# Row-grouped spread and bias matmuls, strided sums of squares, and x with four weights staged as f32 and cast by GpSimd, in an eight-core attention and feed-forward kernel

## The edit

- A spread matmul used a 128-row weight of which 16 rows were not zero. Now the expert weights are copied into four 32-row groups (wts4, wfm on 128 partitions), and four spreads run as four 32-row matmuls at row offsets 0, 32, 64, 96, each into its own bank. The eight bias matmuls of the output groups are treated in the same way.
- The rotation has four banks (3 to 6); mean and mean square share bank 7. Spreads come at two places of the first half of the hidden layer instead of eight, projections between them, and output groups alternate with the second half of the hidden layer.
- The seven VectorE adds of the squares become two reductions over a strided view.
- x, U, WOT, R1T and WQ come as 32 plain f32 pieces of 128x2048 through a ring of six staging buffers; GpSimd casts each piece to bf16. bf16 x has three buffers instead of four. The fold of the bias uses 32-column groups.

```diff
+def _pieces():
+    order = []
+    for t in range(NT):
+        order += [("x", t, 0), ("x", t, 1)]
+        if 3 <= t < 7:
+            order.append(("U", t - 3))
+    order += [("WOT", q) for q in range(4)]
+    order += [("R1T", q) for q in range(2)]
+    order += [("WQ", q) for q in range(4)]
+    order += [("R1T", q) for q in range(2, 4)]
+    return {p: i for i, p in enumerate(order)}
...
-SPREAD_AT = [(0,), (1, 2), (3,), (4,), (5,), (6,), (7,), ()]
+SPREAD_AT = {0: 0, 3: 1}
+PROJ_AT = [(), (0,), (1, 2), (), (3,), (4, 5), (6, 7), ()]
...
+    stage = [ap_.bitcast(F32)[:, h * 2048:(h + 1) * 2048] for ap_ in (AvFI, AhF, AhI) for h in range(2)]
...
-        e.wait_ge(S["ld_WQ"], 16)
-        e.wait_ge(S["ld_R1T"], 16)
+        cast("WQ", 3)
...
         def v_bank(g):
-            if g >= 3:
-                e.wait_ge(S["v_ev"], g - 2)
-            return 3 + g % 3
+            if g >= 4:
+                e.wait_ge(S["v_ev"], g - 3)
+            return 3 + g % 4
...
-        def spread(s, kc):
-            k = v_bank(vslot(s, "wr", kc))
-            e.matmul(bank[k], rch(Eselb, kc, 128), wfm, start=True, stop=True).then_inc(S["v_mm"], 1)
+        def spread(s, i):
+            for j in range(4):
+                k = v_bank(vslot(s, "wr", 4 * i + j))
+                e.matmul(bank[k], Eselb[32 * j:32 * j + 32, i * 128:(i + 1) * 128], wfm[32 * j:32 * j + 32, :],
+                         start=True, stop=True, tile_position=(32 * j, 0)).then_inc(S["v_mm"], 1)
+
+        def out_bias(s, i):
+            for j in range(4):
+                k = v_bank(vslot(s, "out", 4 * i + j))
+                e.matmul(bank[k], bO[32 * j:32 * j + 32, i * 128:(i + 1) * 128], wfm[32 * j:32 * j + 32, :],
+                         start=True, stop=False, tile_position=(32 * j, 0))
...
-            e.matmul(bank[k], bO[:, dc * 128:(dc + 1) * 128], wfm, start=True, stop=False)
...
             for jc in range(NCH):
                 if s >= 1:
+                    if jc % 4 == 0:
+                        out_bias(s - 1, jc // 4)
+                    out_group(s - 1, jc)
                 h_group(s, 1, jc)
...
+        def add_squares(s, half):
+            e.wait_ge(S["sq"], NCH * (s + 1))
+            e.wait_ge(S["ln"], s)
+            part = slice(half * 256, (half + 1) * 256)
+            e.reduce_sum(varb[:, part], yn[s % 2].rearrange("p (c t) -> p t c", c=NCH)[:, part, :],
+                         AX.X).then_inc(S["sumS"], 1)
...
     def sync_program(e):
+        def stage_in(src, *piece):
+            n = PIECE[piece]
+            if n >= 6:
+                e.wait_ge(S["st_cast"], n - 5)
+            e.dma_start(out=stage[n % 6], in_=src).then_inc(S[f"st_in{n % 6}"], 16)
...
     def gpsimd_program(e):
+        def stage_out(dst, *piece):
+            n = PIECE[piece]
+            e.wait_ge(S[f"st_in{n % 6}"], 16 * (n // 6 + 1))
+            e.tensor_copy(dst, stage[n % 6]).then_inc(S["st_cast"], 1)
+
+        def x_cast(t):
+            if t >= 3:
+                e.wait_ge(S["a_qkv"], 3 * (t - 2))
+                e.wait_ge(S["a_sq"], 2 * (t - 2))
+            for h in range(2):
+                stage_out(x16[t % 3][:, h * 2048:(h + 1) * 2048], "x", t, h)
```

More of the change, by code:

```diff
@@ L28, in _pack_cm, with _pack_halves @@
         m.reshape(r // 128, 128, c).transpose(1, 0, 2).reshape(128, -1))
+def _pack_halves(m):
+    p = _pack_cm(m).reshape(128, NCH, 2, 512)
+    return np.ascontiguousarray(p.transpose(0, 2, 1, 3).reshape(128, -1))
 def _tiles(xb):
@@ L52, in _host_prep @@
     w["U"] = _pack_cm(u)
-    w["bT"] = _pack_cm(np.concatenate([g["L0_ffn_b_fwd"].T, g["L0_ffn_b_inv"].T], axis=1))
+    bt = np.zeros((D, 32), dtype=np.float32)
+    bt[:, 0:16] = np.concatenate([g["L0_ffn_b_fwd"].T, g["L0_ffn_b_inv"].T], axis=1)
+    w["bT"] = _pack_cm(bt)
     r2t = _pack_cm(np.ascontiguousarray(g["L0_ffn_router_w2"].T)).reshape(128, NCH, KEXP)
@@ L71, in _host_prep @@
     w["alpha"] = np.ascontiguousarray(np.repeat(alpha, 128).reshape(128, 1))
-    w["alpha16"] = np.concatenate([np.ones(8, np.float32), np.repeat(alpha, 8)]).reshape(16, 1)
+    al = np.zeros((4, 32, 1), dtype=np.float32)
+    al[:, 0:8] = 1.0
+    al[:, 8:16] = alpha
+    w["alpha16"] = al.reshape(128, 1)
     w["ident"] = np.eye(128, dtype=np.float32)
@@ L106, in _vorder @@
         for k in range(NCH):
-            if s >= 1:
-                order += [(s - 1, "wr", w) for w in SPREAD_AT[k]]
+            if s >= 1 and k in SPREAD_AT:
+                order += [(s - 1, "wr", 4 * SPREAD_AT[k] + j) for j in range(4)]
             if s + 1 < NT:
-                order.append((s + 1, "proj", k))
+                order += [(s + 1, "proj", p) for p in PROJ_AT[k]]
         if s >= 1:
@@ L114, in _vorder @@
             order += [(s, "yw", k), (s, "xv", k)]
-            if s + 1 == NT and k >= 4:
-                order += [(s, "wr", 2 * (k - 4)), (s, "wr", 2 * (k - 4) + 1)]
+            if s + 1 == NT and k in (5, 7):
+                order += [(s, "wr", 2 * (k - 5) + j) for j in range(4)]
     order += [(NT - 1, "out", k) for k in range(NCH)]
@@ L163, in build_program @@
     selS = sb("selS", [128, 16], F32)
-    Eselb = sb("Eselb", [128, NCH * 128], BF16)
-    bO = sb("bO", [128, D], BF16)
+    Eselb = sb("Eselb", [128, 256], BF16)
+    bO = sb("bO", [128, 256], BF16)
     wfm = sb("wfm", [128, TILE], BF16)
@@ L200, in build_program @@
     wts = sb("wts", [128, 64], BF16)
+    wts4 = sb("wts4", [128, 512], BF16)
     SBUF_TOP = 229344
@@ L223, in build_program @@
     Cb = at("Cb", [128, NCH * KR], BF16, 48 * KB)
[L225 to L232, removed]
+    stage = [ap_.bitcast(F32)[:, h * 2048:(h + 1) * 2048] for ap_ in (AvFI, AhF, AhI) for h in range(2)]
+    x16 = [at(f"x16_{i}", [128, NCH * TILE], BF16, (48 + 8 * i) * KB) for i in range(3)]
+    xsq = at("xsq", [128, NCH * TILE], BF16, 72 * KB)
+    wqf = at("wqf", [128, NCH * 384], F32, 32 * KB)
+    wqc = at("wqc", [128, NCH * 384], BF16, 80 * KB)
+    qk = [at(f"qk{i}", [128, 2 * TILE], BF16, (86 + 2 * i) * KB) for i in range(2)]
+    trs = [at(f"trs{i}", [128, 1024], BF16, (90 + 2 * i) * KB) for i in range(2)]
+    nsqj = at("nsqj", [128, TILE], BF16, 94 * KB)
+    ssb = [ssb0, at("ssb1", [128, TILE], F32, 95 * KB)]
     woutb = at("woutb", [128, D], BF16, 48 * KB)
@@ L277, in column_sums, with cast @@
             i.then_inc(done, 1)
+        def cast(*piece):
+            e.wait_ge(S["st_cast"], PIECE[piece] + 1)
         def a_stats(t):
             b0 = 2 * (t % 2)
-            e.wait_ge(S[f"x_in{t % 4}"], 16 * (t // 4 + 1))
             if t >= 2:
                 e.wait_ge(S["a_var"], t - 1)
-            column_sums(b0, negid, x16[t % 4], S["a_negm"])
-            e.wait_ge(S["a_sq"], t + 1)
-            column_sums(b0 + 1, invd, xsq, S["a_msq"])
+            for c in range(NCH):
+                if c % 4 == 0:
+                    cast("x", t, c // 4)
+                i = e.matmul(bank[b0], negid, rch(x16[t % 3], c), start=(c == 0), stop=(c == NCH - 1))
+            i.then_inc(S["a_negm"], 1)
+            for c in range(NCH):
+                if c % 4 == 0:
+                    e.wait_ge(S["a_sq"], 2 * t + c // 4 + 1)
+                i = e.matmul(bank[b0 + 1], invd, rch(xsq, c), start=(c == 0), stop=(c == NCH - 1))
+            i.then_inc(S["a_msq"], 1)
         def a_qkv(t):
@@ L339, in fold_group @@
             for c in range(NCH):
-                i = e.matmul(bank[g % 4], lhs[:, c * lw + lo:c * lw + lo + 128],
+                i = e.matmul(bank[g % 4], lhs[:, c * D + lo:c * D + lo + 128],
                              rhs[:, c * rw + ro:c * rw + ro + 512], start=(c == 0),
@@ L346, in fold_wide @@
             for k in range(k0, k1):
-                fold_group(FOLD[name] + k, lhs, D, (k // 2) * 128, rhs, D, (k % 2) * 512)
+                if name == "M":
+                    fold_group(FOLD[name] + k, lhs, (k % 8) * 128, rhs, D, (k // 8) * 512)
+                else:
+                    fold_group(FOLD[name] + k, lhs, (k % 8) * 128, rhs, 512, (k // 8) * 4096)
         def fold_narrow(name, lhs, rhs):
             for k in range(NCH):
-                fold_group(FOLD[name] + k, lhs, D, k * 128, rhs, KR, 0)
+                fold_group(FOLD[name] + k, lhs, k * 128, rhs, KR, 0)
         e.wait_ge(S["a_var"], NT)
-        e.wait_ge(S["ld_U"], 16)
-        e.wait_ge(S["ld_WOT"], 16)
+        cast("U", 3)
+        cast("WOT", 1)
         fold_wide("UO", 0, 6, Ub, WOTb)
@@ L360, in tensor_program @@
         e.transpose(bank[4][0:1, 0:128], rqk[:, 1:2], identf).then_inc(S["t_rk"], 1)
-        fold_wide("UO", 6, 10, Ub, WOTb)
+        fold_wide("UO", 6, 8, Ub, WOTb)
+        cast("WOT", 3)
+        fold_wide("UO", 8, 10, Ub, WOTb)
         e.wait_ge(S["rk_row"], 1)
@@ L368, in tensor_program @@
             for c in range(NCH):
[L369 to L372, removed]
-        e.wait_ge(S["ld_WQ"], 16)
-        e.wait_ge(S["ld_R1T"], 16)
+                for j in range(4):
```

(219 more changed lines are left out.)

58 lines of the change are left out of this document (30 added, 28 removed).

## What the kernel has to compute

```python
x = x + attn(layernorm(x))     # qkv of 8 heads x 16; softmax over the 16x16 channel products, summed over all tokens
x = x + ffn(layernorm(x))
# ffn:
Q, K = x @ W_Q.T, x @ W_K.T
invQ, invK = Q @ W_inv.T, K @ W_inv.T
# each of two branches (forward: Q, K; inverse: invQ, invK):
prod = einsum(Q_side, V) * cumsum(einsum(K_side, W), axis=tokens)      # 8 experts x rank 64
h = gelu(Q_side @ router_w1.T + router_b1)
weights = softmax(h @ router_w2.T + router_b2 + expert_bias)           # 8 experts
out = (einsum(prod * weights, U) + weights @ b) / (token + 1)
ffn = (fwd + alpha_bi * inv) @ W_O.T
```

## Baseline

| | before |
|---|---|
| time, median of 3 (us) | 937.77 (936.41 to 1083.41) |
| profiled execution: time, span of its slowest core (us) | 937.98, 936.2 |
| TensorE matmul busy | 890.8 us, 95% of the span |
| VectorE, ScalarE, GpSimd busy | 409.5, 261.5, 230.6 us |
| chain of waits, by engine | PE 90%, DMA 5%, DVE 2%, ACT 1%, issue 1% |
| one main-stage tile, 506 to 592 us | PE busy 85.4 us, DVE 46.0, ACT 20.9, POOL 36.9 |
| granted clock, 15 to 33 us, 33 to 60 us, 140 to 165 us | 0.91, 0.87, 0.86 |
| granted clock elsewhere | 1.00 |
| plain f32 load of one tile (ybuf), 2048 KB | 8.6 us from issue to landing |

### Profiler output for the unedited kernel

One profiled execution on the slowest core, in us unless ns is written; L12 is line 12 of the kernel. 1 busy time (PEld: TensorE's weight loads), 2 busy tenths in 40 slices (PEclk: granted clock), 3 DMA queues, 4 the chain that ended last, 5 costly groups with the idle time before them and its releaser, 6 DMA issues.

```text
span 936.2 us, 12385 instructions; the slowest of 8 cores (929.6 to 936.2 us)
## 1 busy us (share of the span) xinstructions
PE 890.8 (95%) x4212; PEld 403.9 (43%) x4297; DVE 409.5 (44%) x656; ACT 261.5 (28%) x389; POOL 230.6 (25%) x203
## 2 busy tenths in 40 slices
PE   2699998999999999999999999999999999999997
PEld 0244443444444344444444444444444444444443
DVE  1333322313322536726725653672672565353263
ACT  2567331331111531330412313133041231311200
POOL 1001000000000562425508225252540822520000
PEclk9799998999999999999999999999999999999999
DMA  9579999124624000130040022013004002001002
GB/s 171 87 127 138 168 212 170 23 46 78 103 60 165 1 1 0 46 135 1 1 180 1 1 90 90 1 46 135 1 1 181 1 1 91 1 1 55 36 1 90
DMA packets 10892, 64.08 MB, mean 68 GB/s; under 512 B 2512, under 2 KB 2896, under 8 KB 7248
## 3 DMA queue, kind: packets, MB, share of 16 engines
q0 software_dynamic: 3456, 27.99, 18.2%
q1 hardware_dynamic: 7376, 35.31, 10.1%
HBM read 74.50 MB, written 16.78 MB: 97 GB/s over the span
## 4 chain that ended last, share of the span: by engine, by line
PE 90%; DMA 5%; DVE 2%; ACT 1%; issue 1%; DVEq 0%; ACTq 0%; POOLq 0%
PE pb L426 23%; PE pb L460 23%; PE pb L340 17%; PE pb L474 12%; PE pb L294 4%; DMA WQb<-WQ 4%; PE pb L276 3%; DMA x<-xT 2%; PE pb L470 2%; PE pb L466 1%; PE pb L442 1%; PE pb L436 1%; ACT xsq L796 1%; PE pb L481 1%; DVE cumS L685 1%
## 5 line engine op out<-in xcount | busy, mean ns | idle before, releaser
L891 ACT ACTIVATE hsb<-pb,r1bS 128x512 bf16<-128x512 f32 x128 | 87.8, 687 | 228.5 <-PE pb L426 224.6
L460 PE MATMUL pb<-yn,R1Tb 128*128 128x512 bf16 x500 | 120.3, 379 | 2.4 <-DVE cumS L685 1.7
L426 PE MATMUL pb<-yn,AhF 128*128 128x512 bf16 x501 | 119.9, 379 | 2.0 <-DVE R1Tb L592 1.1
L474 PE MATMUL pb<-P,UO 128*128 128x512 bf16 x501 | 119.2, 379 | 0.4
L426 PE MATMUL pb<-yn,AhI 128*128 128x512 bf16 x502 | 114.0, 379 | 0.5
L1005 POOL TENSOR_TENSOR yn<-ybuf,accM 128x512 bf16<-128x512 f32 x56 | 69.0, 1270 | 156.3 <-ACT accM L911 156.3
L674 DVE TENSOR_TENSOR_SCAN cumS<-onesCol,carry,pb 128x512 f32<-128x512 f32 x56 | 71.6, 1279 | 79.6 <-PE pb L460 79.6
L460 PEld LDWEIGHTS pb<-yn,R1Tb 128*128 128x128 bf16 x512 | 49.8, 99 | 60.9 <-issue 3.1
L474 PEld LDWEIGHTS pb<-P,UO 128*128 128x128 bf16 x512 | 50.1, 98 | 60.2
L426 PEld LDWEIGHTS pb<-yn,AhF 128*128 128x128 bf16 x512 | 49.3, 98 | 61.3 <-issue 2.9
L426 PEld LDWEIGHTS pb<-yn,AhI 128*128 128x128 bf16 x512 | 49.4, 98 | 60.3 <-issue 2.0
(11 more groups left out here) (178 smaller groups left out, 943.5 us busy)
## 6 DMA issues: line engine op xcount, KB each, us to landing
ybuf<-xT SPq DMA_DIRECT2D x8, 2048.0 KB, 8.6
outT<-ybuf SPq DMA_DIRECT2D x32, 512.0 KB, 2.6
x<-xT POOLq DMA_DIRECT2D x8, 1024.0 KB, 12.2
Ub<-U POOLq DMA_DIRECT2D x1, 2048.0 KB, 22.4
WOTb<-WOT POOLq DMA_DIRECT2D x1, 2048.0 KB, 34.1
R1Tb<-R1T POOLq DMA_DIRECT2D x1, 2048.0 KB, 46.4
WQb<-WQ POOLq DMA_DIRECT2D x1, 2048.0 KB, 34.2
WINTb<-WINT POOLq DMA_DIRECT2D x1, 2048.0 KB, 21.9
```

Of the source, the lines that this page charges most:

```text
L426: i = e.matmul(bank[n % 2], w[:, c * D + jc * 128:c * D + (jc + 1) * 128], rch(yn[s % 2], c), start=(c == 0), stop=(c == NCH - 1))
L460: i = e.matmul(bank[k], w[:, c * KR + (kc % 4) * 128:c * KR + (kc % 4 + 1) * 128], rch(yn[s % 2], c), start=(c == 0), stop=(c == NCH - 1))
L474: i = e.matmul(bank[k], UO[:, kc * D + dc * 128:kc * D + (dc + 1) * 128], rch(P2, kc), start=False, stop=(kc == NCH - 1))
L891: e.activation(hsb[n % 6], bank[n % 2], AF.Gelu, bias=r1bS[:, k % 8:k % 8 + 1]).then_inc(S["gelu"], 1)
```

## Timing with the edit

Change in run time: -1.6%.

The changed kernel took 922.2 us (median of four runs, 918.4 to 924.7), the kernel before 937.5 us beside it: ratio 0.984, 95% interval 0.982 to 0.986, so 15 us faster. The forecast was 911 us. The spans of the eight cores now lie between 912.0 and 919.6 us; before, between 929.6 and 936.2 us.

What follows compares the result with a forecast made beforehand. The prediction took TensorE to bound the kernel nearly everywhere, so main-stage time is a sum of matmul slots. Its sum was 937.8 - 13 - 14 + 1 = 911 us, 8 in 10 between 894 and 929.

Steps and rivals of the forecast that it cites:

- the main stage: Spread and bias matmuls: thirty-two row groups at 0.40 to 0.50 us replace 128 full slots (27.7 us), saving 12 to 15 us.
- the front: Before the main stage: stage A ends 5 to 9 us earlier and the fold's WQ wait goes, 11 to 15 us saved.
- the tail: Four spreads in a row and the longer last tile may give back 1 to 2 us.
- All 32 casts end near 120 us, so the fold no longer waits: Front, fold: WQ, landing at 142.8 us before, no longer delays it; 3 us idle and 3 us of low clock go.
- The start: Start of stage A: x0 in bf16 by about 13 us, first q, k, v group at 26 to 30 instead of 38.6.
- The casts' pace: Stage A: 2048-column casts some 3.5 us each, three per tile (10.5 us) against TensorE's 9.3, giving back 3 to 5 us.

## Review

### Why the prediction was half right: the main stage as forecast, the front and the tail not

The time fell from 937.5 to 922.2 us, within the forecast range (894 to 929) and in the forecast direction, but by 15 us where 27 were forecast (the sum as written gives 911.8). It stayed just within 2%, to which the forecast had given 0.25; faster by over 2% had 0.70.

Where the time went, between the slowest cores of the two profiled executions (936.2 and 919.6 us): the main stage's first cumulative group came at 331.5 us instead of 338.1, 6.6 us gained where 11 to 15 were forecast for the front; from there to the last tile's first cumulative group 13.0 us were gained (544.1 to 531.1), where 12 to 15 were forecast; the last tile took 53.9 us instead of 50.8, 3.1 us lost where 1 to 2 were forecast.

- **The main stage: right.** The forecast took four row-grouped matmuls for 0.40 to 0.50 us, from the router's column groups, and 12 to 15 us in all. Measured: 0.43 us for four where full ones take 0.86, and 1.9 us less per tile (78.1 to 76.2). With all 128 rows put back and the new order kept, six tiles took 464.7 us instead of 454.9 (466.0 in the kernel before), so 1.64 us a tile is the row groups and about 0.2 the order and the fourth bank. The Trainium skill, "TensorEngine Tiling (Array Packing)", section Theoretical Speedup, allows up to four times for a contraction of 32. This trace shows two times, 0.86 to 0.43 us: 0.33 us for the group and 0.10 us on the group behind it. The Trainium skill, "TensorEngine Tiling (Array Packing)", section Key Properties, says that changing the tiling mode drains the engine. A slower following group (1.83 us against 1.73) agrees with that.
- **The front: the step that failed.** "All 32 casts end near 120 us, so the fold no longer waits" asked when the casts end, and not whom they hold up. They did end at 118 to 120 us, and the wait for WQ did go. But GpSimd waits for the end of stage A with the ring's six pieces loaded or on their way, and then casts five to seven pieces without a visible pause. VectorE's maximum over 128x2 values, on the path of the attention scale, took 0.17 us in the kernel before; now it stood still for 7.0 to 10.7 us, behind four to six casts of the train. The evictions of the UO fold stood behind it in VectorE's order, and TensorE stopped for 2.1 to 4.6 us (4.2 on the slowest core). On the four cores that stopped longest (4.0 to 4.6 us) the granted clock fell after the stop (0.81 from 112 to 120 us on one of them); on the other four (2.1 to 2.6 us) it stayed at 1.00. With the casts held back until the norms were done, the maximum took 0.17 us, the stop was gone, and the kernel took 914.0 us. With the same wait put behind the first two of these casts, the maximum lasted until the second ended, 1.5 us, and the kernel took 913.2 us in one run. The train of casts is the main cause of the missing gain: 8 of 11 us. The Trainium skill, "SBUF — State Buffer", section Who interferes with whom, says that VectorE's `tensor_scalar` may use the port pair that it shares with GpSimd, and that whichever issues first keeps it for a whole instruction. The traces agree that it waits (0.17 us alone, 1.5 us behind one cast), and go further: the wait lasts through four to six instructions in a row. That the shared ports are the reason is not shown by any run here.
- **The start: mis-sized.** The first q, k, v group was forecast at 26 to 30 us and came at 34.5 on the slowest core (38.6 before). ScalarE held the square of the second x tile behind a scale that waits for VectorE's rework of the qkv weights. With those two swapped it came at 28.9 to 32.1 us, and the kernel took 910.8 us; the train of casts then also had gaps and the maximum lasted only 1.5 to 5.2 us, so not all of that is the start.
- **The casts' pace: wrong the other way.** A cast of a 128x2048 piece was put at 3.5 us from one of 512 columns (0.88 us), with 3 to 5 us given back in stage A. It takes 1.9 us, and stage A kept its 9.3 us per tile. That error made up for part of the others.
- **The tail: mis-sized.** The forecast gave back 1 to 2 us in all. With spreads in fours, four evictions of about 0.65 us stood behind the last branch product; that ate the eight matmul slots (1.7 us) saved there (50.9 us against 50.8), and three cores lost a further 3 us to the lower clock (53.9). With the order of before in the last tile alone the stretch took 49.0 us on every core, none lost its clock there, and the kernel took 918.4 us.

Holding back the casts and putting back the tail's order together gave 910.4 us, with all cores within 1.6 us of each other. The time of the slowest of eight cores had been set by whichever core drew the longest train or lost its clock.

### What to carry to other kernels

Work moved to an idle engine is not free because that engine has time: look at which small operations of its neighbour run beside it, above all where a full ring lets it work without a pause, and what stands behind them. Judge a part of a change by its own stretch of the trace, since the time of the slowest core mixes in whatever varies elsewhere. Grouping work in fours saves slots in the middle of a pipeline and lengthens the last eviction chain at its end, where nothing hides it.

### What the runs showed of the hardware that was not expected

- A VectorE operation on 256 values stood still through up to six successive GpSimd casts of 1.9 us, though each cast ended while it waited. In the changed kernel it ended within 0.04 us of the end of the last of them: on six cores a pause of 0.07 to 1.1 us followed that cast, on the other two none can be seen, and what let it in there is open. A VectorE multiplication of two 128x1 tiles in SBUF waited too, for the one cast that ran beside it (1.4 to 1.8 us on six cores, 0.16 on the two where none ran). A VectorE reduction to 128x2 (0.16 us) ran beside a cast on every core without waiting.
- The two strided reductions of the squares took 3.67 us each (2048 bf16 values per partition, 1 KB apart), 7.3 us a tile against 5.6 for the seven adds; no wait of TensorE came from them.
- A GpSimd cast of 2048 columns costs 1.9 us, 0.92 ns a column; the casts of 512 columns in the kernel before cost 0.88 us each, 1.7 ns a column, and 0.61 us in the changed one. Why the short casts were slower before is not shown.
